# Gated two-layer cross-attention on one core: a new order in the loop of layer 0, another opening, and six units of layer 1's context spectra moved ahead of the experts

## The chip, the core and the metric

The kernel runs on one core of one Trainium2 chip. The core has five engines with a queue each: TensorE (PE, matrix products; PEld loads its weights), VectorE (DVE), ScalarE (ACT), GpSimd (POOL) and SyncE (SP, which issues DMA transfers). The metric is the time of one execution on the device in microseconds; less is better. The profile comes from one execution that was recorded by the hardware.

## What is computed

The input is `x` (8 batches of 256 tokens, width 256) and a context of 77 tokens a batch, in float32. Each of two layers adds a gated cross-attention and a gated feed-forward network:

```python
x = x + jnp.tanh(g_xattn[0]) * _L0_xattn_ref(_layernorm(x, axis=-1), ctx_1024, ...)
x = x + jnp.tanh(g_ffn[0]) * _L0_ffn_ref(_layernorm(x, axis=-1), ...)
x = x + jnp.tanh(g_xattn[1]) * _L1_xattn_ref(_layernorm(x, axis=-1), ctx_1024, ctx_1024, ...)
x = x + jnp.tanh(g_ffn[1]) * _L1_ffn_ref(_layernorm(x, axis=-1), ...)
```

`_L0_xattn_ref` is softmax attention with 16 heads. `_L0_ffn_ref` routes each token to the expert with the largest logit (8 experts with room for 256 tokens; a token's place is the count of earlier tokens of the same expert, and tokens beyond the room get nothing) and applies a gelu network of 256 x 1024 x 256. `_L1_xattn_ref` is an autocorrelation attention: keys and values are projected from the context, spectra of queries and keys are multiplied, the mean correlation over all channels gives five shifts per batch, and shifted values are mixed by a softmax of their correlations. `_L1_ffn_ref` is a gated network whose inputs and weights are rounded to 127 steps.

## The kernel before

The program of each engine is written out by hand in one block (`block.sync`, `block.gpsimd`, `block.tensor`, `block.scalar`, `block.vector`). An engine works its queue strictly in the order of its code, and semaphores tie the engines to each other. So the order of the calls in each engine's `body` is the schedule: a wait holds up everything behind it on that engine.

Layer 0's attention is a pipeline over 8 rounds, one batch (two tiles of 128 tokens) each. `body(r)` works on several rounds at once: `b` is round r, `n` and `n2` are the next two, `p` the one before (in the changed kernel `pp` and `p3` two and three before). For a round there come in turn: the statistics and the norm (`norm1`), turning the tokens (`turn_in`) and projecting the queries (`proj`), the keys laid out by heads (`keys` on POOL), `scores` in PSUM for each of two tiles, the row maximum and its subtraction (`less_max`, DVE), `probs` (exponential, ACT), `sums` (DVE), `normalise` (POOL), `turn` (PE) with `copy_probs` (ACT), `attend` (PE, against `values` from POOL), `copy_attended` (ACT) and `project` (PE), `residual1` and `norm2`, the router (`turn_router`, `router` on PE), the choice of the expert (`choose`, DVE), counting places (`positions` on PE, `place` on DVE) and the `scatter` of the rows to DRAM by expert (POOL). Many of these share one PSUM bank each, so one engine's product waits for another engine's last read.

The opening ahead of round 0 projects the keys (`k0`) and values (`v0`) of all batches. The values go out to DRAM and come back in another layout (SP: store, then load) before `values` can use them.

After the loop come 8 experts (`dsp_turn`, `up`, `down`), whose rows SP loads from DRAM once everything is scattered. `up` is the first product of an expert. Behind the experts follow the give-back of the rows to token order, the residual, the norm, the query spectra, the correlation, the top-k and the mixing in the spectrum, then the last network.

The context's keys and values of layer 1 and their spectra are made in 8 units: `kv_time(n)` (PE, projection of two batches), `bias_kv(n)` (DVE, bias), `kv_freq(n)` (PE, spectrum) and `copy_kf(n)` (ACT). Units 0 to 3 are keys, 4 to 7 values. Before, units 0 and 1 run ahead of the experts, 2 and 3 behind them, 4 and 5 around the correlation and 6 and 7 after it. They need only the context and weights.

In the profile, `ps` is PSUM, and many tiles are carved out of one buffer called `pool`; so the line tells what an instruction is: L686 is the product helper, L762 `scores`, L788 `turn`, L821 `turn_router`, L837 to L840 `positions`, L725 `kv_freq`, L910 `dsp_turn`, L1155 `copy_probs`, L1482 to L1493 `place`.

## Time and profile before

| quantity | value |
|---|---|
| median of 3 runs | 488.89 us (488.36 to 489.2) |
| profiled execution | 489.45 us, its span 487.5 us |
| mean granted clock of TensorE | 0.925 |
| busy PE / PEld | 410.9 us (84%) / 309.4 us (63%) |
| busy DVE / ACT / POOL | 269.7 us (55%) / 203.7 us (42%) / 213.7 us (44%) |
| opening, to the third round's scores | 0 to 51.37 us |
| five rounds of the loop | 51.37 to 136.34 us |
| last rounds, units 0 and 1, loads of the experts | 136.34 to 193.22 us |
| experts | 193.22 to 307.43 us |
| units 2 and 3, give-back, first norm | 307.43 to 321.56 us |
| query spectra | 321.56 to 361.62 us |
| correlation, top-k, units 4 to 7 | 361.62 to 383.29 us (the time products of 4 and 5 just ahead) |
| mixing, last network | 383.29 to 487.50 us |

A granted clock of 1.00 is 2.4 GHz, 0.50 is 1.2 GHz. "Idle before" is the time that an engine waited ahead of an instruction, with the instruction that let it go; a wait of an engine that nobody waits for costs nothing.

### The profile page before, as it was taken

The numbers are of one execution on the slowest core, as the hardware profiler recorded it, in microseconds if no ns is written. First come the engines' busy times: TensorE is split into PE (matmuls) and PEld (weight loads), VectorE is DVE, ScalarE is ACT, GpSimd is POOL, SyncE is SP. The second block draws the span as 40 slices with busy tenths as digits, with TensorE's granted clock in tenths as the row PEclk, the third lists the DMA queues.
The fourth block names the chain that finished last, engine by engine and source line by source line (L and its number), as shares of the span: only waits on it lengthen the run. The fifth ranks groups of instructions, "written<-read, shape, count | busy, mean of one in ns | idle before, by whom it ended". The sixth has DMA issues, their size and how long they took to land.

```text
span 487.5 us, 6505 instructions
## 1 busy us (share of the span) xinstructions
PE 410.9 (84%) x2128; PEld 309.4 (63%) x2128; DVE 269.7 (55%) x567; ACT 203.7 (42%) x373; POOL 213.7 (44%) x327
## 2 busy tenths in 40 slices
PE   4867997798887758999999999989996999398275
PEld 3646786676675534888888888657764788133132
DVE  1367778977975243543011100258768687459885
ACT  0434655755744421522222221354422345697561
POOL 4228656767646222121111111146775675264153
PEclk9987999999997885999999999989998999699697
DMA  8499800000000002555664520230000000000013
GB/s 270 139 338 388 295 2 14 9 24 23 1 22 25 21 19 77 163 190 186 226 226 153 187 94 31 83 121 1 1 1 1 0 0 1 0 2 1 0 65 108
DMA packets 20105, 42.72 MB, mean 88 GB/s; under 512 B 2359, under 2 KB 14482, under 8 KB 17900
## 3 DMA queue, kind: packets, MB, share of 16 engines
q1 hardware_dynamic: 18188, 37.06, 22.8%
q0 software_dynamic: 1888, 5.30, 3.1%
q8 instruction: 15, 0.25, 0.2%
q14 instruction: 14, 0.11, 0.1%
HBM read 31.56 MB, written 11.14 MB: 88 GB/s over the span
## 4 chain that ended last, share of the span: by engine, by line
PE 52%; DVE 19%; issue 12%; POOL 10%; ACT 5%; DMA 1%; POOLq 0%; DVEq 0%; SPq 0%; ACTq 0%
PE ps L686 40%; PE ps L762 3%; PE ps L725 3%; POOL wbuf L621 3%; POOL rstd L511 2%; PE ps L788 2%; DVE pool L1419 2%; DVE den L1428 2%; DVE mx L1413 2%; DVE mx L1414 1%; DVE wbuf L1644 1%; DVE wbuf L1783 1%; DVE pool L1422 1%; DVE hmaxs L1739 1%; DMA w0b<-in_w 1%
## 5 line engine op out<-in xcount | busy, mean ns | idle before, releaser
L686 PE MATMUL ps<-dspT,wbuf 128*128 128x256 f32 x256 | 57.9, 385 | 0.0
L686 PE MATMUL ps<-wbuf,pool 128*128 128x256 f32 x256 | 56.4, 379 | 0.0
L1263 ACT ACTIVATE pool<-ps,b 128x256 f32<-128x256 f32 x64 | 26.7, 470 | 70.5 <-PE ps L686 70.5
L1173 ACT ACTIVATE xn<-x,nmr,rstd 128x256 f32<-128x256 f32 (+1 forms) x64 | 35.0, 594 | 45.7 <-POOL nmr L513 44.1
L686 PEld LDWEIGHTS ps<-dspT,wbuf 128*128 128x128 f32 x256 | 49.0, 194 | 6.9 <-issue 0.3
L686 PEld LDWEIGHTS ps<-wbuf,pool 128*128 128x128 f32 x256 | 48.6, 190 | 6.6
L1587 DVE TENSOR_TENSOR pool<-ps,b 128x512 f32<-128x512 f32 x8 | 5.5, 692 | 84.8 <-PE ps L686 84.8
L596 POOL DMA_INDIRECT expert_rows_by_token<-pool,eids x16 | 15.7, 980 | 83.1 <-DVE pool L1587 80.7
L534 POOL TENSOR_TENSOR pool<-pool,rden 128x1232 f32<-128x1232 f32 x16 | 36.0, 2251 | 11.4 <-DVE rden L1432 11.3
L506 POOL TENSOR_TENSOR nmean<-zeroc,mv 128x2 f32<-128x2 f32 x32 | 7.0, 220 | 76.9 <-DVE mv L1400 76.9
L1155 ACT COPY pool<-ps 104x512 f32<-104x512 f32 x48 | 26.5, 585 | 23.4 <-PE ps L788 23.4
L1396 DVE BATCH_NORM_STATS2 st<-x 128x6 f32<-128x256 f32 x64 | 24.1, 417 | 17.3 <-DMA x<-in_x 7.6
L762 PE MATMUL ps<-pool 64*128 64x154 f32 (+1 forms) x192 | 27.3, 383 | 4.6 <-DVE pool L1422 4.6
L788 PE MATMUL ps<-ident,pool 128*104 128x128 f32 x192 | 28.9, 290 | 2.1 <-POOL pool L534 1.1
L686 PE MATMUL ps<-w1b,w0b 128*128 128x512 bf16 (+1 forms) x96 | 24.0, 398 | 5.6 <-DVE w1b L1717 3.0
L1413 DVE TENSOR_REDUCE mx<-ps 128x12 f32<-128x924 f32 x16 | 17.4, 1089 | 19.9 <-PE ps L762 19.9
L788 PEld LDWEIGHTS ps<-ident,pool 128*104 128x104 f32 x192 | 24.2, 174 | 6.2 <-issue 2.9
L686 PE MATMUL ps<-pool 104*64 104x256 f32 x192 | 26.4, 432 | 1.2 <-ACT pool L1155 0.8
L762 PEld LDWEIGHTS ps<-pool 64*128 64x128 f32 x192 | 20.8, 195 | 9.9 <-issue 7.3
L511 POOL TENSOR_TENSOR rstd<-vare,mhalf 128x2 f32<-128x2 f32 x32 | 24.4, 764 | 3.7 <-ACT xn L1173 1.3
L1428 DVE TENSOR_REDUCE den<-pool 128x16 f32<-128x1232 f32 x16 | 22.6, 1415 | 4.6 <-ACT pool L1143 4.5
L686 PE MATMUL ps<-pool,wbuf 128*128 128x256 bf16 x96 | 17.5, 320 | 8.1 <-DVE wbuf L1783 8.1
(217 smaller groups left out, 842.4 us busy)
## 6 DMA issues: line engine op xcount, KB each, us to landing
wbuf<-in_w SPq DMA_DIRECT2D x16, 1024.0 KB, 5.0
dispatched<-pool SPq DMA_DIRECT2D x4, 514.0 KB, 9.8
dsp<-dispatched SPq DMA_DIRECT2D x8, 257.0 KB, 5.7
expert_rows_by_token<-pool SPq DMA_DIRECT2D x4, 512.0 KB, 13.6
pool<-expert_rows_by_token SPq DMA_DIRECT2D x8, 256.0 KB, 4.5
out<-x SPq DMA_DIRECT2D x8, 256.0 KB, 2.1
x<-in_x SPq DMA_DIRECT2D x1, 1536.0 KB, 8.7
w0b<-in_w SPq DMA_DIRECT2D x4, 256.0 KB, 6.6
```

What stands on the lines that cost most here:

```text
L511: gp.tensor_tensor(o[:], v[:], mhalf[:], ALU.pow).then_inc(rs.sem, 1)
L534: gp.tensor_tensor(prob[:, u, :, 0:TC], prob[:, u, :, 0:TC], rden[:, u][:, :, None].broadcast_to([P, H, TC]), ALU.mult).then_inc(nz.sem, 1)
L596: gp.indirect_dma_start(out=ytok, out_offset=bass.IndirectOffsetOnAxis(ap=eids[:, bass.ds(r.n * 2 + t, 1)], axis=0), in_=yex[:, r.parity, ...
L686: return pe.matmul(o, l, r, start=(k == 0), stop=(k == n - 1))
L762: ins = pe.matmul(ps[:, bank, at * TC:(at + hi - lo) * TC], qT[rows, r.parity, c, t * P:(t + 1) * P], kbd[rows, r.parity, c, lo:hi, :].rea ...
L788: ins = pe.transpose(ps[0:KR, bank, o * P:(o + 1) * P], heads[:, c::KC], ident[:])
L1155: act.copy(probT[0:KR, g * NH:(g + 1) * NH, t * P:(t + 1) * P], ps[0:KR, 4 + (NG * t + g + t) % 2, :].rearrange("p (c s) -> p c s", s=P)). ...
L1173: act.activation(dst(t), x[:, r.n * 2 + t, :], ACT.Identity, bias=nr[:, t:t + 1], scale=rr[:, t:t + 1]).then_inc(ap.sem, 1)
L1263: act.activation(hid[:, r.parity, f], ps[:, 2 + f // 2, (f % 2) * CAP:(f % 2 + 1) * CAP], ACT.Gelu_apprx_tanh, bias=b1[:, bass.ds(r.n * FK ...
L1396: dv.bn_stats(s[:, t], tile_of(r, t)).then_inc(ln.sem, 1)
L1413: dv.tensor_reduce(mx[:, t, 0:whole * SH].rearrange("p (n h) -> p n h", h=SH), s, AX_X, ALU.max)
L1428: dv.tensor_reduce(den[:, t], prob[:, u, :, 0:TC], AX_X, ALU.add).then_inc(dn.sem, 1)
```

## The change

The change has three parts.

**Order in the loop.** PE works the router's choice two rounds back and the positions three rounds back, instead of one and two; ACT, POOL and DVE follow, with one round more. On PE `attend` stands at the end of the body, behind the projections of the next rounds. On DVE the maximum (`largest`) and its subtraction (`less_max`) are called apart, and so are the sums and their reciprocal (`inverse`); small operations with a number as operand (`ntop`, `slot`, `keep`, `skip`) become operations of two tiles, with constants in tiles (`capc`, `farc`, `zeroc`).

PE in the second half of a round. Before, from the first `turn` of the second tile to the next round's scores; the five small products are `positions`:

```order
L788 MATMUL ps<-ident,pool 104x128 x8
L837 MATMUL ps<-seen,onesb 128x8
L840 MATMUL ps<-mask,trib 128x8
L837 MATMUL ps<-seen,onesb 128x8
L839 MATMUL ps<-mask,onesb 128x8
L840 MATMUL ps<-mask,trib 128x8
L686 MATMUL ps<-pool,w0b 128x256 x4
L788 MATMUL ps<-ident,pool 104x128 x4
L821 MATMUL ps<-ident,xn 128x128 x4
L686 MATMUL ps<-pool 64x256 x12
L686 MATMUL ps<-wg,pool 128x8 x4
L762 MATMUL ps<-pool 128x308 x2
```

After, from `turn_router` (L843) over the second tile's scores (L784), `turn` (L810), the router and `proj` to `attend` and the next scores:

```order
L843 MATMUL ps<-ident,xn 128x128 x4
L784 MATMUL ps<-pool 128x308 x2
L784 MATMUL ps<-pool 128x154 x4
L810 MATMUL ps<-ident,pool 104x128 x8
L715 MATMUL ps<-wg,pool 128x8 x4
L810 MATMUL ps<-ident,pool 104x128 x4
L715 MATMUL ps<-pool,w0b 128x256 x4
L715 MATMUL ps<-pool 64x256 x12
L784 MATMUL ps<-pool 128x308 x2
```

The router's transposes moved ahead of the second scores, the positions behind the next first ones, and `attend` last.

DVE in a round. Before, from the sums of a tile over its successor's maximum, `less_max` and `place` (L1482 to L1493):

```order
L1428 TENSOR_REDUCE den<-pool 128x16
L1432 RECIPROCAL rden<-den 128x16
L1413 TENSOR_REDUCE mx<-ps 128x12
L1414 TENSOR_REDUCE mx<-ps 128x4
L1419 TENSOR_TENSOR pool<-ps,mx 128x12x77
L1422 TENSOR_TENSOR pool<-ps,mx 128x4x77
L1482 TENSOR_TENSOR lm<-ps,mask 128x16
L1483 TENSOR_REDUCE pos<-lm 128x2
L1486 SCALAR_TENSOR_TENSOR slot<-eidx,pos 128x2
L1487 TENSOR_SCALAR keep<-pos 128x2
L1489 TENSOR_SCALAR skip<-keep 128x2
L1493 TENSOR_TENSOR slots<-slot,skip 128x2
```

After, from the sums:

```order
L1477 TENSOR_REDUCE den<-pool 128x16
L1484 RECIPROCAL rden<-den 128x16
L1457 TENSOR_REDUCE mx<-ps 128x12
L1458 TENSOR_REDUCE mx<-ps 128x4
L1534 TENSOR_TENSOR lm<-ps,mask 128x16
L1535 TENSOR_REDUCE pos<-lm 128x2
L1468 TENSOR_TENSOR pool<-ps,mx 128x12x77
L1471 TENSOR_TENSOR pool<-ps,mx 128x4x77
L1537 TENSOR_TENSOR slot<-eidx,pos 128x2
L1538 TENSOR_TENSOR over<-pos,capc 128x2
L1540 TENSOR_TENSOR over<-over,farc 128x2
L1545 TENSOR_TENSOR slots<-slot,over 128x2
```

`lm`, which frees the bank of the positions, moved ahead of the subtraction, and one small operation went away.

**Units 0 to 5 ahead of the experts** (`EARLY = 6`). PE at the end of the loop. Before, from the time products of units 0 and 1 over the last router and positions to the spectra and the first expert's turns:

```order
L686 MATMUL ps<-w1b,ctxT 77x256 x8
L821 MATMUL ps<-ident,xn 128x128 x4
L686 MATMUL ps<-wg,pool 128x8 x4
L837 MATMUL ps<-seen,onesb 128x8
L840 MATMUL ps<-mask,trib 128x8
L837 MATMUL ps<-seen,onesb 128x8
L839 MATMUL ps<-mask,onesb 128x8
L840 MATMUL ps<-mask,trib 128x8
L725 MATMUL ps<-kv,dft 128x512 x4
L910 MATMUL ps<-ident,dsp 128x128 x8
```

After, from the last router's transposes (L747 is `kv_freq`, L715 with `w1b` `kv_time`); behind the last row come two more time products and three more spectra, and then the expert's turns:

```order
L843 MATMUL ps<-ident,xn 128x128 x4
L747 MATMUL ps<-kv,dft 128x512 x2
L715 MATMUL ps<-wg,pool 128x8 x4
L747 MATMUL ps<-kv,dft 128x512 x2
L715 MATMUL ps<-w1b,ctxT 77x256 x4
L859 MATMUL ps<-seen,onesb 128x8
L862 MATMUL ps<-mask,trib 128x8
L859 MATMUL ps<-seen,onesb 128x8
L861 MATMUL ps<-mask,onesb 128x8
L862 MATMUL ps<-mask,trib 128x8
L715 MATMUL ps<-w1b,ctxT 77x256 x4
L747 MATMUL ps<-kv,dft 128x512 x2
```

A spectrum now stands between the last router's transposes and the router, and a spectrum and a time product between the router and the positions.

**Opening.** SP loads two tiles of `x` first, and the keys' weights ahead of the values'. PE projects half of the keys, then the first scores' inputs, and the values in four groups between that work; ACT copies them out of PSUM instead of DVE; the norm's statistics are taken for several rounds at once (`SETS`). POOL's wait for the values' load stands at `values` of the first body.

The diff, cut to its core (in the loop of DVE, ACT and POOL the order is that of the calls shown):

```diff
+K_BANK = ((3, 7), (6, 3))
+V_BANK = (7, 6, 3, 7)
+EARLY = 6
+SETS = ((0, 1), (1, 2), (2, 3), (3, 6), (6, B))
...
+            sp.dma_start(x[:, 0:2, :], xv[:, 0:2, :]).then_inc(ld["x0"], 16)
             sp.dma_start(ctxT[:], a["ctxT"]).then_inc(ld["ctxT"], 16)
+            sp.dma_start(w0[:, 1], a["w0"][:, 1]).then_inc(ld["w0k"], 16)
+            sp.dma_start(w0[:, 0], a["w0"][:, 0]).then_inc(ld["w0q"], 16)
+            sp.dma_start(x[:, 2:6, :], xv[:, 2:6, :]).then_inc(ld["x1"], 16)
             sp.dma_start(w0[:, 2], a["w0"][:, 2]).then_inc(ld["w0v"], 16)
...
             def body(r):
                 if r.shift(2).valid:
                     keys(r.shift(2))
+                if r.n == 0:
+                    gp.wait_ge(vld, 16)
+                    values(r)
+                if r.shift(1).valid:
+                    values(r.shift(1))
+                if r.shift(-3).valid:
+                    scatter(r.shift(-3))
+                if r.n < 2:
+                    scales1(3 + r.n)
+                if r.shift(1).valid:
+                    normalise(r.shift(1), 0)
                 if r.shift(-1).valid:
                     scales_of(r.shift(-1), ln2, rs2, ap2, mv2, vare2, rstd2, nmean2, nmr2)
...
             def body(r):
-                b, n, n2, p = r, r.shift(1), r.shift(2), r.shift(-1)
+                b, n, n2, p, pp, p3 = r, r.shift(1), r.shift(2), r.shift(-1), r.shift(-2), r.shift(-3)
                 if n.valid:
                     scores(n, 0)
+                if p3.valid:
+                    positions(p3)
...
                 if n2.valid:
                     turn_in(n2)
+                if pp.valid:
+                    turn_router(pp)
                 if n.valid:
                     scores(n, 1)
                 if b.valid:
                     turn(b, 1, 0)
                     turn(b, 1, 1)
-                if r.shift(-2).valid:
-                    positions(r.shift(-2))
...
+                if r.n == B + 1:
+                    pe.wait_ge(x1s.sem, x1s.at(Round(0, B - 1, B)))
+                    kv_freq(0)
+                if pp.valid:
+                    router(pp)
+                if b.valid:
+                    turn(b, 1, 2)
                 if n2.valid:
                     proj(n2)
                 if b.valid:
-                    turn(b, 1, 2)
-                if p.valid:
-                    turn_router(p)
-                if b.valid:
                     attend(b)
-                if p.valid:
-                    router(p)
...
+            k0(0, 0)
+            k0(1, 0)
...
+            k0(0, 1)
+            pe.wait_ge(ld["w0q"], 16)
             proj(first)
+            scores(first, 0)
+            pe.wait_ge(ek0.sem, 1)
+            k0(1, 1)
...
+            v0(0)
             turn_in(second)
...
+            v0(1)
+            scores(first, 1)
+            proj(second)
...
+            v0(2)
+            pe.wait_ge(eV, 2)
+            v0(3)
...
             for n in range(B + 2):
                 body(Round(0, n, B))
-            pe.wait_ge(x1s.sem, x1s.at(Round(0, B - 1, B)))
-            kv_freq(0)
             kv_freq(1)
+            kv_time(2)
+            body(Round(0, B + 2, B))
+            kv_time(3)
+            for n in range(2, EARLY):
+                kv_freq(n)
+                if n + 2 < EARLY:
+                    kv_time(n + 2)
...
                 if r.static and r.n == 0:
-                    pe.wait_ge(eKF, 4)
+                    pe.wait_ge(eKF, 2 * EARLY)
...
-            kv_time(2)
-            kv_time(3)
...
-            kv_freq(2)
             pe.wait_ge(ewp, 7)
-            kv_freq(3)
...
-            kv_time(4)
-            kv_time(5)
...
-            kv_freq(4)
-            kv_freq(5)
             kv_time(6)
             kv_time(7)
...
             def body(r):
-                p, n, pp = r.shift(-1), r.shift(1), r.shift(-2)
+                b, p, n, pp, p3 = r, r.shift(-1), r.shift(1), r.shift(-2), r.shift(-3)
+                if b.valid:
+                    inverse(b, 1)
+                if n.valid:
+                    largest(n, 0)
+                if p3.valid:
+                    place(p3, True)
                 if n.valid:
                     less_max(n, 0)
-                if pp.valid:
-                    choose(pp)
+                if p3.valid:
+                    place(p3, False)
                 if p.valid:
                     residual1(p)
                     norm2(p)
+                if r.n < 2:
+                    norm1(3 + r.n)
                 if n.valid:
                     sums(n, 0)
+                    largest(n, 1)
+                    inverse(n, 0)
                     less_max(n, 1)
                 if pp.valid:
-                    place(pp, True)
-                    place(pp, False)
-                if r.shift(3).valid:
-                    norm1(r.shift(3))
+                    choose(pp)
                 if n.valid:
                     sums(n, 1)
```

On ACT, `copy_attended(b)` and `norm2(p)` stand at the end of the body, `norm1(n3)` ahead of the last `copy_probs`, and `copy_router(pp)` behind `probs(n, 0)`; all six `copy_kf` of the moved units follow the loop there. On DVE the biases of the moved units stand around the last `choose` and `place`.

## Rows read from the trace of the kernel before

**Rows 1.** Busy us of PE, PEld, DVE, ACT, POOL; clock, DMA, GB/s by stretch.
```profile
51.37:136.34 84.97, 74.04 (x542) 59.60 (x540) 68.78 (x170) 50.15 (x97) 57.06 (x83) 1.00 0.12 43
...
136.34:193.22 56.88, 42.99 (x233) 29.37 (x233) 26.84 (x103) 19.32 (x45) 22.36 (x34) 0.78 0.09 28
...
307.43:321.56 14.13, 11.11 (x67) 6.58 (x65) 6.03 (x17) 7.73 (x14) 3.77 (x7) 1.00 0.51 165
...
361.62:383.29 21.67, 17.04 (x59) 10.69 (x59) 14.87 (x24) 4.45 (x10) 13.22 (x12) 0.84 0.00 1
```

**Rows 2.** The same view, of one round of the loop.
```profile
101.78:119.06 17.28, 14.96 (x110) 11.92 (x109) 14.40 (x38) 10.08 (x20) 12.09 (x19) 1.00 0.05 17
```

**Rows 3.** Timeline of PE, same round: start, us, work, [idle before <-releaser].
```profile
114.78 0.63 PE L821 MATMUL ps<-ident,xn 128*128 128x128 f32 x4 [0.94 <-DVE lm L1482]
```

**Rows 4.** The chain of waits, same round: start, us, what.
```profile
113.04 1.12 DVE pool L1419
...
114.55 0.09 DVE lm L1482
```

**Rows 5.** Timelines of DVE and POOL, small operations beside and without POOL's product.
```profile
97.59 0.58 DVE L1486 SCALAR_TENSOR_TENSOR slot<-eidx,pos 128x2 f32<-128x2 f32 x1
...
95.90 2.25 POOL L534 TENSOR_TENSOR pool<-pool,rden 128x1232 f32<-128x1232 f32 x1
...
161.75 0.16 DVE L1486 SCALAR_TENSOR_TENSOR slot<-eidx,pos 128x2 f32<-128x2 f32 x1
```

**Rows 6.** Timelines of PE, SP's queue and POOL in the opening.
```profile
6.22 9.64 PE L686 MATMUL ps<-w0b,ctxT 128*77 128x256 f32 x32 [6.22 <-DMA w0b<-in_w]
...
24.42 1.63 PE L762 MATMUL ps<-pool 64*128 64x308 f32 x12
...
16.67 0.29 SPq L398 DMA_DIRECT2D values_by_head<-pool  x1
...
20.87 0.31 SPq L401 DMA_DIRECT2D pool<-values_by_head  x1
...
37.95 1.75 POOL L527 TENSOR_TENSOR pool<-pool,keyrows 104x256 f32<-104x256 f32 x3
```

**Rows 7.** Timelines of PE and POOL from the loop's end to the experts.
```profile
150.23 5.00 PE L686 MATMUL ps<-pool 104*64 104x256 f32 x24
...
164.34 4.50 PE L686 MATMUL ps<-pool 104*64 104x256 f32 x24
...
171.71 3.66 PE L686 MATMUL ps<-w1b,ctxT 128*77 128x256 f32 x16
...
181.08 0.17 PE L840 MATMUL ps<-mask,trib 128*128 128x8 bf16 x1
...
184.38 7.17 PE L725 MATMUL ps<-kv,dft 77*128 77x512 f32 x8 [3.13 <-DVE kv L357]
...
193.22 8.35 PE L686 MATMUL ps<-dspT,wbuf 128*128 128x256 f32 x32
...
201.85 7.07 PE L686 MATMUL ps<-dspT,wbuf 128*128 128x256 f32 x32
...
189.73 0.18 POOL L588 COPY eids<-dsp 128x2 uint32<-128x2 uint32 x1 [3.14 <-DMA dsp<-dispatched]
```

**Rows 8.** Windows of PE alone: busy us, granted clock, DMA share, GB/s.
```profile
185.40:188.80 3.40, 3.40 (x6) 0.50 0.25 59
...
195.60:199.00 3.40, 3.40 (x17) 0.99 0.00 0
```

**Rows 9.** Timelines of PE and DVE behind the experts and at the top-k.
```profile
315.76 3.60 PE L725 MATMUL ps<-kv,dft 77*128 77x512 f32 x8
...
361.62 1.99 PE L686 MATMUL ps<-corrm,pc 128*128 128x256 f32 x8 [0.48 <-DVE pc L1610]
...
374.67 0.69 PE L1035 MATMUL ps<-ident,wbuf 128*128 128x128 f32 x2 [4.17 <-DVE wbuf L1649]
...
315.89 0.88 DVE L1596 SCALAR_TENSOR_TENSOR x<-pool,gk,x 128x256 f32<-128x256 f32 x2 [3.91 <-DMA pool<-expert_rows_by_token]
```

More of the change, by code:

```diff
@@ L571, in body @@
                 if r.shift(1).valid:
-                    values(r.shift(1))
-                    normalise(r.shift(1), 0)
-                if r.shift(-2).valid:
-                    scatter(r.shift(-2))
-                if r.shift(3).valid:
-                    scales1(r.shift(3))
-                if r.shift(1).valid:
                     normalise(r.shift(1), 1)
-            for n in range(B + 2):
+            for n in range(B + 3):
                 body(Round(0, n, B))
@@ L1244, in _ @@
             act.activation(clips[:], clips[:], ACT.Exp, scale=-1.0).then_inc(tan.sem, 1)
-            probs(first, 1)
-            act.wait_ge(vst, 16)
-            for n in range(B + 2):
+            for n in range(B + 3):
                 body(Round(0, n, B))
@@ L1254, in copy_kf @@
                     act.copy(kvf[:, j, u, m].rearrange("p b d -> p (b d)"), ps[:, banks[m], :]).then_inc(eKF, 1)
-            for n in range(2):
+            for n in range(EARLY):
                 copy_kf(n)
@@ L1403, in tile_of, with norm1, largest @@
                 return x[:, r.n * 2 + t, :]
-            def norm1(r):
-                statistics(r, ln1, rs1, st, mv)
-            def less_max(r, t):
+            def norm1(i):
+                lo, hi = (2 * b for b in SETS[i])
+                for n in range(lo, hi):
+                    dv.bn_stats(st1[:, n], x[:, n, :]).then_inc(ln1, 1)
+                dv.wait_ge(ln1, lo + hi)
+                for n in range(lo, hi):
+                    dv.bn_aggr(mv1[:, n], st1[:, n]).then_inc(ln1, 1)
+            def largest(r, t):
                 dv.wait_ge(pS.sem, pS.at(r, t + 1))
@@ L1516, in _ @@
             dv.wait_ge(ld["x0"], 16)
-            norm1(Round(0, 0, B))
-            for b in range(B):
-                dv.wait_ge(pV, b // 2 + 1)
-                dv.tensor_copy(v0s[:, :, :, b], ps[0:TC, 4 + b // 2, (b % 2) * D:(b % 2 + 1) * D].rearrange("k (g h d) -> k h g d", h=HB, d=DH)).then_inc(eV, 1)
-            norm1(Round(0, 1, B))
+            norm1(0)
             dv.wait_ge(ld["x1"], 16)
-            norm1(Round(0, 2, B))
+            norm1(1)
             dv.wait_ge(consts.sem, CONSTS)
-            less_max(Round(0, 0, B), 0)
-            less_max(Round(0, 0, B), 1)
-            sums(Round(0, 0, B), 0)
-            sums(Round(0, 0, B), 1)
+            first = Round(0, 0, B)
+            largest(first, 0)
+            less_max(first, 0)
+            norm1(2)
+            largest(first, 1)
+            sums(first, 0)
+            less_max(first, 1)
+            inverse(first, 0)
+            dv.wait_ge(ld["x2"], 16)
+            sums(first, 1)
             dv.wait_ge(tan.sem, 2)
-            for n in range(B + 2):
+            for n in range(B + 1):
                 body(Round(0, n, B))
+            dv.wait_ge(ld["bias"], 64)
+            late = Round(0, B - 2, B)
+            place(late, True)
+            place(late, False)
+            bias_kv(dv, 0)
+            bias_kv(dv, 1)
+            choose(late.shift(1))
+            bias_kv(dv, 2)
+            place(late.shift(1), True)
+            place(late.shift(1), False)
+            for n in range(3, EARLY):
+                bias_kv(dv, n)
             dv.reciprocal(grec[:], gsum[:]).then_inc(bulk, 1)
```

227 lines of the change are left out of this document (121 added, 106 removed).

## The prediction

> **What bounds the kernel now.** I read first the busy time by stretches, cut where the loop of layer 0 starts and ends [rows 1]. Five rounds of that loop, from 51.37 to 136.34 us, take 84.97 us, and no engine is full in them: TensorE is busy 74.04 us, VectorE 68.78. After them come 56.88 us up to the first product of the experts, at a mean clock of 0.78. The experts (193 to 307 us) are full of TensorE work and the change leaves them alone. The stretch behind them (14.13 us) and that of the top-k (21.67 us) are where four of the six moved units stand.
>
> Next one steady round [rows 2]: 17.28 us, TensorE busy for 14.96 of them, VectorE 14.40, GpSimd 12.09, ScalarE 10.08. So TensorE idles 2.32 us a round. The timeline shows the longest of its waits [rows 3]: 0.94 us before the router's transposes, for VectorE. The chain of waits [rows 4] says why: the PE queue stands behind VectorE's `less_max` (1.12 us for its larger part) and then `lm`, the last reader of a PSUM bank. It is a loop between two engines that are both nearly full, and each waits for the other in turn.
>
> **The change part by part.** All sums go against the profiled execution (489.45 us), which lies 0.56 us above the median 488.89; I take 0.56 off at the end.
>
> *The opening.* Before, all values are projected first (9.64 us of products from 6.22), and the first scores come at 24.42 [rows 6]. After, keys come first, and I get the first scores to end near 17 instead of 26: 6.8 for the weights, 3.4 for three quarters of the keys, 0.6 and 1.9 for turning and projecting the queries, the rest for the copies and the keys' expansion between them. But the values then come late. Behind those scores stand 1.1 us of keys, 0.6 and 1.9 for the second round's turning and projection, 1.6 of scores and four groups of values. The values ran 9.64 us for 32 matmuls, partly cold; at the pace of other matmuls of this width 7.0. That is 12.2, so 29.2, and 0.8 for ScalarE's last copy: 30.0. The store and the load of the values follow on SP: the load was issued 4.20 us after the store (20.87 against 16.67), and I take as much again to land, so 38.2. GpSimd had not waited for them at 37.95; now its two expansions (1.75 each) start there, the statistics of round 3 stand behind them on its queue to about 43.3, and ScalarE's norm of round 3 stands ahead of the last copy before the first `attend`. That starts at 45 and ends, at a clock that fell in the wait, at 49.5. Against 51.37 this is -1.8. The ends: -5.5 if the round trip lands 4 us sooner, +5 if what stands behind it lengthens as in the fifth rival.
>
> *The rounds.* Positions and the router's choice stand a round later, so PE no longer has in its queue a product whose input VectorE makes just ahead of it. The work per round is the same: one small operation fewer on VectorE. The bound is PE's 14.96, if no wait is left; I take 15.3 for three full rounds, 15.0 for the one before them and 13.9 for the first, which has no router yet: 74.8 instead of 84.97, -10.2. The upper end is today's pace. VectorE, at 14.40 of work, is right behind PE: what is late next is `largest`, which must be through before `less_max` frees the banks.
>
> Here a rule speaks against the change. Some of VectorE's small operations take 0.58 us beside a running 2.25 us product of GpSimd, and 0.16 without one [rows 5]: this is a wait for GpSimd. The change writes `slot`, `over` and `ntop` with two SBUF inputs each. The Trainium skill (SBUF — State Buffer, "SBUF: two separate sides") says that VectorE and GpSimd share a port pair that is locked for a whole instruction, and that a VectorE operation with two SBUF inputs needs it against a GpSimd operation that reads SBUF. By that rule four operations a round stay exposed, and the gain would be that of the third rival; the row for `slot`, which has two SBUF inputs, agrees.
>
> *The drain and the filler.* Before, 56.88 us, and the first product group of the experts took 8.35 us where the next took 7.07 [rows 7], 1.3 more: 58.2. In it attend(6) and attend(7) took 5.00 and 4.50 us at a low clock, and the two spectra 7.17 us where two take 3.60 at full clock [rows 7, 9]. After, at full clock: 1.6 for the scores; 13.4 for the rest of that round; 12.9 for the last (attend(6) to attend(7) took 13.6 from end to end before, with a slow attend); 12.4 from the last `attend` to the last positions, as before (168.84 to 181.25); 1.0 and 1.8 where a spectrum and a time product now fill waits of that chain longer than they last. That is 43.1. Behind it come three time products (3.66 for two) and four spectra (3.60 for two), 12.7, and the expert's turns, 1.9: 57.7. The scatter and load of the dispatched rows took 8.5 us from the last positions (181.25) to the landing (189.73) and lie under this. So -0.5.
>
> But the clock. Before, PE was idle 3.13 us ahead of kv_freq(0), which began at 184.38, and the granted clock was 0.50, its 1.2 GHz level; it stayed there while PE worked without a break through both spectra, and was back at 2.4 GHz only from some 195.6 on [rows 7, 8]. These gaps are still there after (router, choice, positions), and the fillers in them would then run at half: kv_freq(0) adds 2.8 instead of 1.0, kv_freq(1) and kv_time(2) 5.4 instead of 1.8. That is 5.4 more, and 0.3 for a part of the next filler: 63.4, +5.2. I take this, as the row of the same product in the same place is the nearest; the ends are -0.5 and the fourth rival.
>
> *What leaves the later stages.* Behind the experts PE waited for the give-back of the experts' rows, which landed at 315.89, and then for the norm; time products and spectra lay in front of that [rows 9]. Taking them away shortens nothing; two spectra copies leave ScalarE ahead of the norms, -0.4. But PE now idles from 311.5 on, so the next products may start cold: they ran some 3.4 us at low clock as it is, and may run up to 1.7 longer, +0.85. The correlation waits for VectorE (0.48), and the top-k's product waited 4.17 with the other units in the gap: moving two of them gains nothing, but without time products ahead of the correlation its 1.99 us may double; between 0 and 1.9 I take +1.3. Together +1.7.
>
> Sum: -1.8 - 10.2 + 5.2 + 1.7 = -5.1. From 489.45 that is 484.3, and by the median 483.8.
>
> **The rivals.**
> Second: PE stays at full clock through the drain because the filler closes its gaps. Then the drain gives -0.5 instead of +5.2: 478.1. For it: at 171.71 time products ran at full speed in the drain of before [rows 7]; against it, the spectra there did not.
> Third: the wait is not gone but renamed. VectorE meets GpSimd's products with two or three of its small operations a round, 0.4 us each time (0.58 less 0.16 [rows 5]), and stands behind `largest`; the rounds come to 16.3 and half of their gain is lost: 488.9, no change.
> Fourth, on the other side: the filler runs at half clock to its end, as the spectra did up to the experts' first product [rows 8]. Its 12.7 us take 25.4; with 0.3 counted, 12.4 more: 496.2, slower. It decides against the change once more than 6 us of that filler's full-speed time runs at half. For it: the unbroken work from 184.38 to 193 did not lift the clock. Against: it rose at last, and the filler is longer.
> Fifth: the values' round trip, now on the path, is as slow with the new traffic of weights around it that the opening is 3 us later than before: 488.6, no change.
>
> **How the numbers follow.** Forecast 0.50 (its own range 480.0 to 487.5), second 0.18, third 0.14, fourth 0.10, fifth 0.08. The predicted time is the forecast's, 483.8. The range takes in the second and the third with their spread and leaves out the fourth and the edges: 476.5 to 490.5. A difference of 0.2% (1.0 us) is about what a measurement of this kernel can tell from none. Faster: 0.50 + 0.18 + 0.04 + 0.02 = 0.74; same: 0.06 of the third and 0.03 of the fifth, 0.09; slower: 0.10 + 0.04 + 0.03 = 0.17.
>
> **What would show it.** Rounds: starts of the scores 15.0 to 15.3 us apart with PE busy 98% or more; 16 and over with small VectorE operations of 0.5 us or more is the third rival. Opening: scores of round 2 at 49.5, and GpSimd waiting for the values' load near 38. Drain: granted clock 0.50 in kv_freq(0), kv_freq(1) and kv_time(2) and 1.00 in the last spectra; all at 1.00 is the second rival, all at 0.50 the fourth. Later: the stretch behind the experts as long as before, the correlation 2 to 4 us. Most dangerous is the drain: the forecast and its rivals there lie 18 us apart, and no row shows how long the clock stays down under this mix.

## The result, and the profile after

The changed kernel takes 480.62 us (median of 4 runs, 480.06 to 482.64) against 488.85 for the kernel before: a ratio of 0.984 [0.981, 0.987], 8.2 us less. Predicted were 483.8 us, with a range of 476.5 to 490.5. The profiled execution took 480.06 us, its span is 478.30. Single executions of one kernel differ by up to some microseconds with the clock that TensorE was granted, so single stretches are read from the traces and kernels are compared by medians.

Cut at the same events, the two spans differ so (an event is the start of the product named; the first product group of the experts counts with the row of the filler, as in the prediction):

| stretch | before | after | difference | predicted |
|---|---|---|---|---|
| opening, to the scores of round 2 | 51.37 | 50.20 | -1.17 | -1.8 |
| five rounds | 84.97 | 70.51 | -14.46 | -10.2 |
| drain and filler, to the first experts' product | 56.88 | 62.88 | +6.00 | +5.2 with the next row |
| the first product group of the experts | 8.35 | 7.14 | -1.21 | |
| rest of the experts, to the mixing | 181.72 | 181.33 | -0.39 | +1.7 |
| mixing, last network | 104.21 | 106.24 | +2.03 | 0 |
| sum | 487.50 | 478.30 | -9.20 | -5.1 |

The stretches of the changed kernel, with the same columns as [rows 1] and [rows 2]: the five rounds together, two of them, the drain, the stretch behind the experts, the top-k, and the end.

```profile
50.20:120.71 70.51, 69.84 (x526) 56.36 (x524) 64.08 (x145) 46.86 (x87) 49.48 (x64) 1.00 0.34 122
...
91.94:106.08 14.14, 14.14 (x111) 11.51 (x109) 13.51 (x30) 9.70 (x20) 10.37 (x12) 1.00 0.06 20
...
106.08:120.71 14.63, 14.20 (x112) 11.55 (x110) 13.97 (x35) 9.25 (x19) 10.78 (x15) 1.00 0.06 19
...
120.71:183.59 62.88, 54.91 (x300) 38.03 (x298) 34.97 (x126) 26.61 (x62) 25.92 (x41) 0.89 0.08 27
...
296.80:310.55 13.75, 4.00 (x41) 2.75 (x40) 4.43 (x14) 5.69 (x10) 3.54 (x7) 0.73 0.54 170
...
350.40:372.06 21.66, 14.81 (x50) 9.90 (x51) 12.73 (x22) 2.62 (x7) 13.09 (x12) 0.76 0.00 1
...
372.06:478.30 106.24, 80.21 (x356) 48.43 (x358) 77.66 (x125) 58.23 (x82) 49.37 (x66) 0.82 0.06 20
```

In a round TensorE is now busy all the time: 14.14 of 14.14 us, where it was 14.96 of 17.28. Of the five, the first waits 0.24 us and the last 0.43 (14.20 of 14.63, for VectorE).

The opening, in timelines of SP's queue, GpSimd, ScalarE and TensorE:

```profile
28.74 0.29 SPq L411 DMA_DIRECT2D values_by_head<-wbuf  x1
...
32.93 0.31 SPq L414 DMA_DIRECT2D pool<-values_by_head  x1
...
38.73 3.47 POOL L542 TENSOR_TENSOR pool<-pool,keyrows 104x256 f32<-104x256 f32 x6 [3.35 <-DMA pool<-values_by_head]
...
44.00 0.20 POOL L576 TENSOR_TENSOR nmr<-nmean,rstd 128x6 f32<-128x6 f32 x1
...
44.30 1.09 ACT L1217 ACTIVATE xn<-x,nmr,rstd 128x256 f32<-128x256 f32 x2 [4.21 <-POOL nmr L576]
...
46.01 4.27 PE L715 MATMUL ps<-pool 104*64 104x256 f32 x24 [3.74 <-ACT pool L1191]
```

The store goes out at 28.74, the load 4.19 us later; GpSimd now stands 3.35 us for it where it did not wait before [rows 6], and the first `attend` comes at 46.01 behind ScalarE's norm, which stands behind GpSimd's statistics (`nmr`, 44.00), which stand behind the values.

The drain, in timelines of TensorE and GpSimd, and its granted clock in windows of TensorE (columns as in [rows 8]):

```profile
155.62 0.18 PE L859 MATMUL ps<-seen,onesb 128*128 128x8 bf16 x1 [1.75 <-DVE seen L1520]
...
157.78 3.75 PE L747 MATMUL ps<-kv,dft 77*128 77x512 f32 x4 [0.24 <-DVE kv L369]
...
162.90 3.76 PE L747 MATMUL ps<-kv,dft 77*128 77x512 f32 x4
...
166.45 3.62 PE L715 MATMUL ps<-w1b,ctxT 128*77 128x256 f32 x8
...
169.87 0.21 PE L859 MATMUL ps<-seen,onesb 128*128 128x8 bf16 x1
...
178.72 3.60 PE L747 MATMUL ps<-kv,dft 77*128 77x512 f32 x8
...
183.59 7.14 PE L715 MATMUL ps<-dspT,wbuf 128*128 128x256 f32 x32 [0.39 <-DVE dspT L1645]
...
179.02 0.18 POOL L617 COPY eids<-dsp 128x2 uint32<-128x2 uint32 x1 [3.17 <-DMA dsp<-dispatched]
```

```profile
152.00:156.00 4.00, 2.16 (x19) 1.00 0.01 2
...
160.00:164.00 4.00, 4.00 (x12) 0.50 0.07 25
...
168.00:172.00 4.00, 4.00 (x19) 0.74 0.00 0
...
172.00:176.00 4.00, 4.00 (x14) 1.00 0.09 32
```

PE stood 1.75 us ahead of positions(6); from some 156 on the clock is 0.50, and kv_freq(0), kv_freq(1) and kv_time(2) take 3.75, 3.76 and 3.62 us, twice their full-speed time. The last positions come at 169.87. Then the clock is back, the last two spectra take 3.60 us together, and PE is busy to the experts. The experts' rows had landed at 179.02, while the filler ended at 182.15.

### The profile page after: what moved, and what is told of

Same layout as the page of the kernel before. It is cut to its first block, busy times and chain, and to the rows that moved or that the text cites. A ratio compares the mean times of both kernels' runs of the same rounds, so it can differ in the third digit from the quotient of the medians.

```text
span 478.3 us, 6472 instructions
## 1 busy us (share of the span) xinstructions
PE 409.0 (86%) x2126; PEld 308.2 (64%) x2128; DVE 268.2 (56%) x560; ACT 206.7 (43%) x382; POOL 210.8 (44%) x317
## 4 chain that ended last, share of the span: by engine, by line
PE 58%; DVE 18%; issue 9%; POOL 6%; DMA 4%; ACT 3%; ACTq 0%; SPq 0%; DVEq 0%; POOLq 0%
PE ps L715 45%; PE ps L1043 3%; PE ps L747 3%; PE ps L784 2%; DVE den L1477 2%; PE ps L810 2%; POOL rstd L526 2%; POOL wbuf L670 1%; DMA pool<-values_by_head 1%; DVE pool L1468 1%; DVE wbuf L1846 1%; DVE hmaxs L1802 1%; PE ps L1045 1%; DMA w0b<-in_w 1%; DVE st L1435 1%
## 5 line engine op out<-in xcount | busy, mean ns | idle before, releaser
L715 PE MATMUL ps<-dspT,wbuf 128*128 128x256 f32 x256 | 56.6, 379 | 0.4 <-DVE dspT L1645 0.4
L715 PE MATMUL ps<-wbuf,pool 128*128 128x256 f32 x256 | 56.4, 379 | 0.0
L715 PEld LDWEIGHTS ps<-wbuf,pool 128*128 128x128 f32 x256 | 48.6, 190 | 6.6
L715 PEld LDWEIGHTS ps<-dspT,wbuf 128*128 128x128 f32 x256 | 48.1, 190 | 6.8 <-issue 0.6
L1209 ACT ACTIVATE xn<-x,nmr,rstd 128x256 f32<-128x256 f32 (+1 forms) x48 | 26.2, 593 | 30.4 <-POOL nmr L528 30.2
L784 PE MATMUL ps<-pool 64*128 64x154 f32 (+1 forms) x192 | 27.4, 384 | 4.8 <-DVE pool L1471 4.1
L810 PE MATMUL ps<-ident,pool 128*104 128x128 f32 x192 | 29.1, 291 | 0.8 <-ACT pool L1191 0.8
L715 PE MATMUL ps<-w1b,w0b 128*128 128x512 bf16 (+1 forms) x94 | 24.6, 412 | 5.8 <-DVE w1b L1780 3.4
L784 PEld LDWEIGHTS ps<-pool 64*128 64x128 f32 x192 | 20.8, 196 | 12.7 <-issue 8.4
L1477 DVE TENSOR_REDUCE den<-pool 128x16 f32<-128x1232 f32 x16 | 22.7, 1420 | 10.2 <-ACT pool L1179 10.2
L561 POOL DMA_INDIRECT dispatched<-xn,slots x16 | 16.3, 1019 | 27.5 <-DVE slots L1545 22.1
L715 PE MATMUL ps<-pool 104*64 104x256 f32 x192 | 23.9, 401 | 5.2 <-ACT pool L1191 3.7
L810 PEld LDWEIGHTS ps<-ident,pool 128*104 128x104 f32 x192 | 24.1, 177 | 3.9 <-issue 1.6
L715 PE MATMUL ps<-pool,wbuf 128*128 128x256 bf16 x96 | 20.8, 364 | 5.8 <-DVE wbuf L1846 5.0
L1179 ACT ACTIVATE pool<-pool 128x1232 f32<-128x1232 f32 x16 | 19.7, 1234 | 10.2 <-DVE pool L1471 10.1
L715 PE MATMUL ps<-dft,xn 128*128 128x256 f32 x64 | 16.5, 407 | 8.9 <-ACT xn L1209 8.9
```

The source lines that it names most:

```text
L561: gp.indirect_dma_start(out=disp, out_offset=bass.IndirectOffsetOnAxis(ap=slots[:, r.parity, t:t + 1], axis=0), in_=xn2[:, r.parity, t, :] ...
L715: return pe.matmul(o, l, r, start=(k == 0), stop=(k == n - 1))
L784: ins = pe.matmul(ps[:, bank, at * TC:(at + hi - lo) * TC], qT[rows, r.parity, c, t * P:(t + 1) * P], kbd[rows, r.parity, c, lo:hi, :].rea ...
L810: ins = pe.transpose(ps[0:KR, bank, o * P:(o + 1) * P], heads[:, c::KC], ident[:])
L1179: act.activation(v, v, ACT.Exp).then_inc(ex.sem, 1)
L1209: act.activation(dst(t), x[:, r.n * 2 + t, :], ACT.Identity, bias=nr[:, t:t + 1], scale=rr[:, t:t + 1]).then_inc(ap.sem, 1)
```

## The experiments

My theory was that of the prediction: the loop's order gives the gain, the moved units cost in the drain, by a clock that falls in its waits, and give nothing later. The rivals were that the units are worth something or free, that VectorE or a port sets the new pace of the rounds, and that the clock falls whatever PE does.

**Units 2 to 5 back in their old places, all else as changed.**

```diff
-EARLY = 6
+EARLY = 2
...
             kv_freq(1)
-            kv_time(2)
             body(Round(0, B + 2, B))
-            kv_time(3)
-            for n in range(2, EARLY):
-                kv_freq(n)
...
             rounds(pe, expert, E, -1, E, 1, 3)
+            kv_time(2)
+            kv_time(3)
...
+            kv_freq(2)
             pe.wait_ge(ewp, 7)
+            kv_freq(3)
...
+            kv_time(4)
+            kv_time(5)
...
+            kv_freq(4)
+            kv_freq(5)
             kv_time(6)
```

> The changed kernel, but units 2 to 5 stand where they stood before (2 and 3 behind the experts, 4 and 5 around the correlation); order of the loop and opening as changed. Theory: those units lengthen the stretch ahead of the experts and shorten nothing behind them. Without them kv_time(2) no longer delays the last positions (169.9 us in the changed kernel's trace, at half clock; the choice was done at 164.7) and the experts' rows land some 9.2 us after the positions: first experts' product near 178 instead of 183.6, less 1.3 for a slow first product; later stages the same: about 476.5 against 480.6. Rival: the units lie under waits that stay anyway, or their old places cost as much as the new ones: 480 to 482.

Measured: 476.89 us (475.91 to 481.38), 0.9757 [0.9724, 0.979] of the kernel before, 3.7 us faster than the changed kernel. Its profile is of the longest of the four executions: the opening took 52.73 us in it and the five rounds 71.92, where the changed kernel's profile has 50.20 and 70.51 for the same work, so only the stretches with the units are read from it. The drain took 58.11 us instead of 62.88, and from the first experts' product to the first query spectrum it was 1.81 us longer (128.77 against 126.96), 1.65 of which is a slow first product group (8.79 us against 7.14). TensorE's timeline:

```profile
172.24 0.17 PE L862 MATMUL ps<-mask,trib 128*128 128x8 bf16 x1
...
180.82 1.97 PE L946 MATMUL ps<-ident,dsp 128*128 128x128 f32 x8 [8.41 <-DMA dsp<-dispatched]
```

PE waits 8.41 us for the experts' rows here: this is the window into which a filler could go for nothing. The moved units overfill it, and one of them stands ahead of it. So in this order the move of the units loses 3.7 us by the medians, and 3.0 by these two stretches.

**The units alone, moved in the kernel before.**

```diff
+EARLY = 6
...
             kv_freq(0)
             kv_freq(1)
+            kv_time(2)
+            kv_time(3)
+            for n in range(2, EARLY):
+                kv_freq(n)
+                if n + 2 < EARLY:
+                    kv_time(n + 2)
...
-            kv_time(2)
-            kv_time(3)
...
-            kv_freq(2)
             pe.wait_ge(ewp, 7)
-            kv_freq(3)
...
-            kv_time(4)
-            kv_time(5)
...
-            kv_freq(4)
-            kv_freq(5)
```

> The kernel before (old loop, old opening) with units 2 to 5 moved ahead of the experts and nothing else. Theory: the gain of the change comes from the loop, and the move alone costs nearly all of its PE time, as in the old order the two first spectra already ended after the experts' rows had landed (191.3 against 189.7 us): 3.6 us of two time pairs and 7.2 of four spectra are added to the path, partly at half clock, 1.3 comes back in a warm first product: 500 to 505. Rival: the move alone is worth something, or nothing, because four units no longer stand in later gaps: 484 to 490.

Measured: 504.28 us (503.63 to 504.47), 1.032 [1.0291, 1.0349], 15.8 us slower than before. TensorE's timeline:

```profile
183.68 7.17 PE L725 MATMUL ps<-kv,dft 77*128 77x512 f32 x8 [3.13 <-DVE kv L358]
...
190.64 5.61 PE L687 MATMUL ps<-w1b,ctxT 128*77 128x256 f32 x16
...
207.84 7.15 PE L687 MATMUL ps<-dspT,wbuf 128*128 128x256 f32 x32 [0.39 <-DVE dspT L1570]
```

The four units stand on the path from 190.64 on, and nothing behind them gives their time back: from the first experts' product to the mixing 188.66 us, against 190.07 in the kernel before, and 1.2 of the difference is the warm first product group (7.15 against 8.35). The gain of the change is the loop's. No run takes the parts of the new loop one by one (the order on PE, `lm` ahead of the subtraction on VectorE, the small operations of two tiles), so what each of them gives stays open.

**The first spectra one gap earlier.**

```diff
                 if r.n == B + 1:
-                    pe.wait_ge(x1s.sem, x1s.at(Round(0, B - 1, B)))
-                    kv_freq(0)
+                    kv_freq(1)
                 if pp.valid:
                     router(pp)
+                if r.n == B:
+                    pe.wait_ge(x1s.sem, x1s.at(Round(0, B - 1, B)))
+                    kv_freq(0)
...
-            kv_freq(1)
             kv_time(2)
...
+                if r.n == B:
+                    dv.wait_ge(ld["bias"], 64)
+                    bias_kv(dv, 0)
+                    bias_kv(dv, 1)
                 if pp.valid:
                     choose(pp)
```

> The changed kernel with the first spectrum put one gap earlier, behind router(6), where PE waited 1.75 us for the choice (153.9 to 155.6), and the second spectrum in the first one's place; the biases of units 0 and 1 go ahead of choose(6) on VectorE. Same work. Theory: the granted clock fell to 0.50 at 156 because PE stood idle in that gap and the one behind it; filled, it stays at 1.00, the spectra take 1.8 us each, the last positions come near 162 instead of 169.9, and the first experts' product near 175.5 instead of 183.6: about 472.5 to 474. Rival: the clock falls there whatever stands in the gap: gain of 1.7 us at most, 479 to 480.5.

Measured: 476.88 us median, but with 470.83 to 480.51 in four runs too wide for an interval; the granted clock of the four, as a mean over the span, was 0.926, 0.920, 0.913 and 0.910, in the order of their times. The profile is of the run of 474.53 us. Its timeline of TensorE, and one window of PE with the clock:

```profile
156.33 1.96 PE L747 MATMUL ps<-kv,dft 77*128 77x512 f32 x4
...
159.52 1.88 PE L747 MATMUL ps<-kv,dft 77*128 77x512 f32 x4
...
163.95 0.18 PE L859 MATMUL ps<-seen,onesb 128*128 128x8 bf16 x1
...
177.61 4.55 PE L715 MATMUL ps<-dspT,wbuf 128*128 128x256 f32 x20 [0.39 <-DVE dspT L1648]
```

```profile
160.00:164.00 4.00, 4.00 (x22) 1.00 0.18 61
```

In this run the theory holds to its numbers: the spectra take 1.9 us each, the last positions come at 163.95, the drain lasts 55.86 us instead of 62.88. The median, though, lies above the 472.5 to 474 us that were expected, and the two longer runs lie in the rival's range; no trace shows whether their clock fell in this place or in another. The other profiles speak for the theory. In all six kernels of this document with the new loop and the gap open (the changed one, the units back, the statistics moved, the two with more work in the rounds, the spare products on the changed kernel) kv_freq(0) took 3.07 to 3.75 us and kv_freq(1) 3.76; in all four with the gap filled (this one and the three built on it below) 1.96 and 1.88. Of the 7.0 us that the drain is shorter here, at most 1.75 are the filled wait itself.

**The statistics of rounds 3 to 5 ahead of the values.**

```diff
                 if r.n == 0:
+                    scales1(3)
                     gp.wait_ge(vld, 16)
                     values(r)
...
-                if r.n < 2:
-                    scales1(3 + r.n)
+                if r.n == 1:
+                    scales1(4)
```

> The changed kernel with one call moved on GpSimd: the statistics of rounds 3 to 5 stand ahead of the wait for the values' load instead of behind the two expansions of the values. Theory: the first attend (46.01 us) waited for ScalarE's norm of round 3 (44.30), which waited for these statistics (44.0), and those stood behind the values; with them at 35.5 to 38 the first attend follows the first expansion at some 41.5 to 42 and the opening is 3.5 to 4 us shorter: 476.5 to 477. Rival: the second wait behind it (values of round 1, the second round's copies) takes its place: 479.5 to 481.

Measured: 476.38 us (474.56 to 477.51), 0.9761 [0.9732, 0.979], 4.2 us faster than the changed kernel. GpSimd and TensorE:

```profile
37.38 0.20 POOL L571 TENSOR_TENSOR nmean<-zeroc,mv 128x6 f32<-128x6 f32 x1 [1.84 <-DVE mv L1451]
...
42.37 2.81 PE L716 MATMUL ps<-pool 104*64 104x256 f32 x24
```

The first `attend` comes at 42.37 instead of 46.01 and runs at full clock (2.81 us instead of 4.27): the opening is 45.11 us, 5.1 shorter. The theory was right on the wait and 1.1 us too low on its price, since the clock that fell in the wait was not counted. The gain is clear of the spread from execution to execution: the four kernels with this call moved opened in 45.11 to 46.24 us, the five with the opening as changed in 49.84 to 53.60.

**More work for one engine in each round**, to see which of them sets the pace. For TensorE, the router's products twice:

```diff
-                for t in range(2):
+                for t in (0, 1, 0, 1):
                     for k in range(DK):
                         ins = mm(ps[:, 7, t * E:(t + 1) * E], x2T[:, t, k], wg[:, k], k, DK)
```

> The changed kernel with the router's eight small products run twice in a row each round (the second pass writes the same sums again): TensorE gets some 0.8 us more a round, no other engine more. Theory: PE alone bounds the new rounds; the four rounds with a router grow from 14.0 to 14.6 by 0.7 to 0.8 us each (the one that waits 0.4 to 1.0 us for VectorE by less), rounds 2 to 7 together 70.5 to 73.5. Rival: VectorE, with 13.1 to 14.0 us of work in them, or a wait between the two sets the pace: rounds grow by under 0.3 us.

For VectorE, one more reduction:

```diff
+                if t == 0:
+                    dv.tensor_reduce(extra[:, r.n], prob[:, u, 0:4, 0:TC], AX_X, ALU.add)
                 dv.tensor_reduce(den[:, t], prob[:, u, :, 0:TC], AX_X, ALU.add).then_inc(dn.sem, 1)
```

> The changed kernel with one more reduction on VectorE each round (308 elements, some 0.45 us, into a tile that nobody reads), on no other engine more. Theory: VectorE has 0.6 to 1 us of room in a round, so the rounds stay within 0.2 us of 14.0 to 14.2, and only the last, which already waited for VectorE, grows by up to 0.45. Rival: VectorE sets the pace as closely as PE: each round grows by 0.4 us or more, the five by over 2.

One execution each (488.38 and 485.02 us; both are read by their rounds alone). Windows of two of the four rounds with a router, first with more for TensorE, then with more for VectorE:

```profile
93.17:108.22 15.05, 15.05 (x119) 12.43 (x117) 13.85 (x35) 10.20 (x20) 10.87 (x14) 1.00 0.06 19
...
108.22:123.28 15.06, 15.06 (x120) 12.43 (x118) 14.14 (x35) 9.19 (x18) 10.95 (x15) 1.00 0.05 19
```

```profile
79.39:93.55 14.16, 14.16 (x111) 11.52 (x109) 13.60 (x29) 9.35 (x17) 10.16 (x12) 1.00 0.06 20
...
108.05:123.20 15.15, 14.27 (x111) 11.55 (x110) 14.49 (x36) 9.39 (x19) 10.91 (x15) 1.00 0.06 18
```

With more for TensorE the four rounds with a router took 14.93, 15.05, 15.05 and 15.06 us instead of 14.04, 14.16, 14.14 and 14.63: 0.9 us each, and 0.4 in the one that had waited; the five took 73.44 us. With more for VectorE they took 14.26, 14.16, 14.50 and 15.15: 0.2, 0, 0.4 and 0.5 more. The added reduction takes 0.44 us. So TensorE bounds the rounds, and VectorE is about half a microsecond behind; by the last two rounds that room is used up, one round earlier than was expected.

**Both improvements together, and with fewer units.** The first spectra one gap earlier and the statistics ahead of the values:

> Both edits together: the first spectra one gap earlier and the statistics of rounds 3 to 5 ahead of the values. Theory: they lie in different stretches and add up: opening 45.1 us instead of 50.2, stretch ahead of the experts 56 instead of 62.9; 5 + 7 below the changed kernel, 468 to 469 in runs where the clock stays up as it did in the profile with the gap filled. Rival: the clock does not stay up in every run, as the spread of that kernel's runs (470.8 to 480.5) suggests: median 471 to 475, with single runs of 475 and more.

Measured: 467.82 us (463.86 to 470.00), 0.9562 [0.953, 0.9595]. Opening 45.84, drain 55.86: the two add up by their stretches (4.4 and 7.0 us), 12.8 us below the changed kernel by the medians.

The same with units 4 and 5 back around the correlation (`EARLY = 4`):

> The same two edits, with units 4 and 5 back around the correlation and only four units ahead of the experts. Theory: of the filler, what lasts longer than the load of the experts' rows is exposed; with six units it ended 2.6 us after the rows had landed, with four it ends before them, so the first experts' product comes some 3 us earlier, less what a colder first product costs (up to 1.3); units 4 and 5 cost nothing in their old places: 466 to 467.5. Rival: PE now waits for the rows, the clock falls ahead of the experts and the gain is gone: 468 to 470.

Measured: 466.29 us (464.32 to 469.17), 0.9554 [0.9529, 0.9579]; the two cannot be told apart. TensorE's timeline of the second:

```profile
165.54 1.97 PE L954 MATMUL ps<-ident,dsp 128*128 128x128 f32 x8 [3.47 <-DMA dsp<-dispatched]
...
167.49 8.74 PE L716 MATMUL ps<-dspT,wbuf 128*128 128x256 f32 x32
```

PE now waits 3.47 us for the rows. The drain is 51.58 us, 4.3 shorter, and 1.6 of that is lost again in a slow first product group (8.74 against 7.15). Both theories had a part.

**Spare products in the last network's waits**, on the changed kernel and on the one with four units:

```diff
+            def spare(bank, count):
+                for _ in range(count):
+                    pe.matmul(ps[:, bank, :], identb[:], wgT[:, 0, 0, 0:NB], start=True, stop=True)
...
             def turn_x(r):
+                if r.n >= 6:
+                    spare(3, 11 if r.n == 6 else 6)
...
             largest_of_all(sc, 1)
+            spare(3, 13)
...
+            pe.wait_ge(hh.sem, hh.at(Round(0, NQ - 1, NQ), VC.index(2) + 1))
+            spare(0, 18)
             largest_of_all(hmx, NMAX)
+            spare(0, 12)
```

> The changed kernel with spare bf16 products (256 of 128 columns' width by 512, none of them read) in TensorE's waits of the last network: 11 and 6 ahead of the last two turns of the tokens, 13 ahead of the first gate products, 18 and 12 around the maximum of the hidden values. Theory: the last stretch grew from 104.2 to 106.2 us although its work is the same, because the granted clock stayed at 0.50 longer behind those waits; with the waits filled it stays at 1.00, the first down products take 3.5 us instead of 6.1 and the stretch takes 104 us or less. Rival: the clock has other reasons there (it differs from run to run), or VectorE's rounding sets the pace of the end: stretch of 105.5 us and more.

> The kernel with four units ahead of the experts, the first spectra one gap earlier and the statistics ahead of the values, with the same spare products in the last network. Theory: as that kernel's profile had a last stretch of 104.2 us without them, at most 1 us is to be had: 464.5 to 466.3, with less spread. Rival: the spare products delay the real ones (each of them stands ahead of a product that may become ready sooner): 467 to 468.

Measured: 476.00 us (474.81 to 477.85), 0.9728 [0.9696, 0.9761], 4.6 below the changed kernel; with four units 462.33 us (461.06 to 463.01), 0.9454 [0.9428, 0.948], the fastest here, 26.1 us below the kernel before. The second expectation missed: it gave the spare products at most 1 us there, and they took 4.0 off the median; the end fell from 104.24 us at a mean clock of 0.88 to 100.98 at 0.96. So the 104.2 us of that kernel, and of the kernel before, were in part low clock as well. Windows of TensorE (busy us, granted clock): two windows of the end, at the same distance from its start, in the kernel before, the changed kernel, and the changed kernel with spare products.

```profile
416.69:424.29 7.60, 2.51 (x11) 0.56 0.00 0
...
460.79:473.29 12.50, 9.66 (x54) 0.82 0.14 48
```

```profile
405.46:413.06 7.60, 2.97 (x11) 0.51 0.00 0
...
449.56:462.06 12.50, 10.92 (x44) 0.50 0.13 42
```

```profile
408.92:416.52 7.60, 5.96 (x30) 1.00 0.00 0
...
453.02:465.52 12.50, 8.79 (x52) 0.86 0.19 63
```

The second windows lie behind PE's wait for the maximum of the hidden values. The changed kernel stays at 0.50 through the whole of that window, the one before was back at full clock in it (mean 0.82). With the waits filled on the changed kernel the end takes 100.58 us, less than in either.

## Why the prediction was right, and where not

Direction, range and the larger mechanisms held; three terms were mis-sized (the rounds, the later stages, the end), the last two of them nearly cancel, and the opening came out near its forecast partly by luck.

**The opening**, -1.8, measured -1.17. The order of the waits is in the trace: GpSimd waits for the values until 38.73 (38.2 forecast), the first `attend` stands behind ScalarE's norm and runs at a low clock, and ends at 50.2 (49.5). The 38.73 hides two misses that nearly cancel: the store went out at 28.74 instead of 30.0, and from the load's issue to GpSimd's start it took 5.80 us, where some 4 had been taken. And the -1.17 is of one execution: the same opening took 49.84 to 53.60 us in the five kernels that have it, so the runs do not show that it gains anything over the 51.37 before (50.62 in the kernel with the units alone). That moving one call takes most of this wait away was not seen.

**The rounds**, -10.2, measured -14.46. The step that failed is "The bound is PE's 14.96, if no wait is left". Hardly a wait was left (0.67 us in five rounds), and the bound is 14.1. The busy time of [rows 2] was not all work: from one start to the next, 0.43 us of the 0.82 were the ends of the three pieces that ran into a wait, which count as busy without anything new behind them; the rest is in the router (0.98 against 0.82), the first projection after a wait (1.83 against 1.73) and the turns. The Trainium skill (Perfetto Trace Analysis, "Tensor Engine Instruction (MATMUL, LD_WEIGHTS)") says that a matmul's end in a profile is an estimate; the 14.96 and 14.14 us for the same products agree. And I put 15.3 on the full rounds, above my own bound.

**The third rival** came true in its mechanism and not in its price. VectorE's and GpSimd's timelines of the changed kernel, first in the drain, then in a round:

```profile
138.27 2.08 DVE L1537 TENSOR_TENSOR slot<-eidx,pos 128x2 f32<-128x2 f32 x1
...
138.08 2.25 POOL L549 TENSOR_TENSOR pool<-pool,rden 128x1232 f32<-128x1232 f32 x1 [1.44 <-DVE rden L1484]
...
82.69 0.48 DVE L1537 TENSOR_TENSOR slot<-eidx,pos 128x2 f32<-128x2 f32 x1
...
83.28 0.47 DVE L1540 TENSOR_TENSOR over<-over,farc 128x2 f32<-128x2 f32 x1
...
83.78 0.54 DVE L1545 TENSOR_TENSOR slots<-slot,over 128x2 uint32<-128x2 f32 x1
...
82.55 1.75 POOL L542 TENSOR_TENSOR pool<-pool,keyrows 104x256 f32<-104x256 f32 x3
```

`slot` took 2.08 us beside GpSimd's long product in the drain. In a round, `slot`, `over` and `slots` took some 0.5 each beside its three short ones, and `ntop` 0.78 beside a long one, against 0.16 alone: with four operations some 1.6 us a round, more than the rival had. The rule quoted in the prediction (the Trainium skill, SBUF — State Buffer, "SBUF: two separate sides") describes them well. But VectorE had room: TensorE sets the pace, as the two loaded kernels show, so these waits cost the rounds little: in the last of the five at most the 0.43 us that PE stood for VectorE, in the others next to nothing.

**The drain and the filler**, +5.2, measured +4.79. Low clock in the first two spectra and the third time product, full clock in the last spectra, positions 5 us late, the rows landed before the filler ended: all as forecast. The kernel with the gap filled, whose work is the same, shows that this was the clock and not the work.

**What leaves the later stages**, +1.7, measured -0.39. "+0.85" for a cold start behind the experts did not come: the first query spectrum took 5.12 us, after 8.92 us of waiting, against 5.38 before. "+1.3" for the correlation came and went: it ran largely at half clock (3.19 us against 1.99), and VectorE's chain began 1.2 us later by that, but its five products with the shifts took 4.16 us instead of 5.12. GpSimd's additions ran beside them for 1.2 us instead of 2.4; that this is the reason, no run tests.

In the changed kernel (TensorE, VectorE), and the five products in the kernel before:

```profile
310.55 5.12 PE L715 MATMUL ps<-dft,xn 128*128 128x256 f32 x16 [8.92 <-ACT xn L1209]
...
350.40 3.19 PE L715 MATMUL ps<-corrm,pc 128*128 128x256 f32 x8 [3.98 <-issue]
...
357.60 4.16 DVE L1707 TENSOR_SCALAR wbuf<-iotaT,cif,cw 128x256 f32<-128x256 f32 x5
```

```profile
367.66 5.12 DVE L1644 TENSOR_SCALAR wbuf<-iotaT,cif,cw 128x256 f32<-128x256 f32 x5
```

**The end**, 0, measured +2.03. It was not among the terms. The work is the same and the granted clock is not (0.82 against 0.88 in the mean); spare products bring it to 0.97 and take 5.7 us off. Why the changed kernel met a lower clock there than the kernel before, behind the same waits, is open: the units alone, moved in the kernel before, showed 106.2 us at 0.82 too, but so did the kernel with the units back (106.2 at 0.84); the one with four units showed 104.2 at 0.88.

So the sum was 4.1 us too small by the two profiles: the rounds gave 4.3 more than expected and the later stages 2.1, the end took 2.0, the opening and the drain 0.2 together. By the medians it is 3.2, as the two profiled executions lie some 0.6 us above and below theirs.

## What to carry to other kernels

In a stretch with waits, TensorE's busy time can be more than its work (14.96 us against 14.14 here): before you take it as a bound, add up the pieces from start to start, and take the length of those that end in a wait from a place where the next piece follows at once. Before you move filler ahead of a stage, measure the window that it is to fill (here 8.41 us of waiting for rows); work placed ahead of that window, or beyond its end, is on the path. A short wait can cost more in clock than in time, so real or spare products in it may be worth more than their place anywhere else.

## What the runs showed of the hardware that I had not expected

With the 1.75 us gap ahead of positions(6) filled, the clock stayed at 1.00 in a place where it had been 0.50 for some 13 us, in each of the four profiles of kernels with the gap filled. The length of a wait alone does not tell whether the clock falls: behind an earlier wait of 1.82 us, which both kernels have, the same eight transposes took 1.10 us in the changed kernel and 1.93 in the one with the gap filled. Spare products, which do nothing, made a kernel 4.6 us faster. The same opening took 49.84, 50.20, 50.76, 52.73 and 53.60 us in five kernels that share it; the first `attend` started at 46.01 to 48.29 us, and took 2.81 us in the shortest, 4.27 and 3.81 in the next two and 5.39 in the two longest.
